# Four tiles' rests multiplied last, transposes in pairs, and a rounding shared between two engines

## The edit

The four first tiles multiply their leading parts and the weights' rests first, and x's rests last, so the order of the three products changes in every tile. W_gcnb's rest goes from GpSimd to VectorE, ahead of x's rests there, and all four `multiply_a` go behind those. The banks of the first tiles are dealt anew. Behind the first four, x's tiles are transposed two at a time. VectorE, in place of ScalarE, rounds tiles 7, 9, 11, 13 and 15. The products on zeros are 256 columns wide in place of 512 (14, 2 and 1 of them), and half as much is zeroed.

```diff
     FIRST = PRO
     HEAD = 4
     LAST = TILES - 1
-    WARM = (7, 1, 1)
+    WARM = (14, 2, 1)
     PAIRS = TILES // 2
...
         def bank_g(t):
-            return acc_e[t % 2] if 2 <= t < HEAD else acc_g[t % 2]
+            return acc_e[t] if t < 2 else acc_g[t % 2]
         def bank_e(t):
-            return acc_g[t % 2] if t < 2 else acc_e[t % 2]
+            return tr[2 + t] if t < 2 else acc_e[t % 2]
         w_sa_in = sem("w_sa_in")
         w_gcnb_in = sem("w_gcnb_in")
...
         block = ctx.enter_context(nc.Block())
+
+        def rounded_on_vector(t):
+            return t >= HEAD + 3 and t % 2 == 1
+
+        def rounded_until(t):
+            return sum(1 for u in range(t + 1) if rounded_on_vector(u) == rounded_on_vector(t))
+
         def node_tiles():
             return range(HEAD, TILES - 2)
...
                 nc.gpsimd.tensor_scalar(row[:, t % ROWS], row[:, t % ROWS], moments[:, t % ROWS, 0:1], rstd[:, t % 2],
                                         ALU.subtract, ALU.mult).then_inc(out_ready, 1)
-            pool.wait_ge(w_gcnb_hi, 1)
-            nc.gpsimd.tensor_tensor(w_lo[:, :, C_G:C_G + D], w_raw[:, :, C_G:C_G + D],
-                                    w_hi[:, :, C_G:C_G + D].bitcast(F32), ALU.subtract).then_inc(w_gcnb_lo, 1)
             pool.wait_ge(w_sa_hi, 1)
             nc.gpsimd.tensor_tensor(w_lo[:, :, 0:D], w_raw[:, :, 0:D], w_hi[:, :, 0:D].bitcast(F32),
                                     ALU.subtract).then_inc(w_sa_lo, 1)
...
                     pe.wait_ge(x_loaded[t // 2], LOADED)
                 if t >= PRO:
                     pe.wait_ge(xT_lo_ready, t - PRO + 1)
+                if HEAD + 2 <= t < HEAD + 4:
+                    pe.wait_ge(h_lo_ready, t - HEAD - 1)
                 if t == SPREAD_AT + 5:
                     pe.wait_ge(sl_spread, 1)
                 for k in range(KC):
...
                 last.then_inc(xT_tr, 1)
             def project_g(t):
-                begin_g(t)
-                end_g(t)
-
-            def begin_g(t):
-                pe.wait_ge(xT_hi_ready, t + 1)
-                if HEAD <= t < HEAD + 2:
-                    pe.wait_ge(h_lo_ready, t - HEAD + 1)
+                leading_g(t)
+                multiply_lo(bank_g(t), t, C_G, G_COLS)
+                rest_g(t)
+
+            def leading_g(t):
+                pe.wait_ge(xT_hi_vector if rounded_on_vector(t) else xT_hi_ready, rounded_until(t))
                 if t >= HEAD:
                     pe.wait_ge(y_lo_ready, t - 1)
                 if t == 0:
                     pe.wait_ge(w_gcnb_hi, 1)
                     pe.wait_ge(small_hi, 1)
                 multiply_hi(bank_g(t), xT_hi, t, C_G, G_COLS, True)
+
+            def rest_g(t):
                 pe.wait_ge(xT_lo_ready, t + 1)
-                multiply_hi(bank_g(t), xT_lo, t, C_G, G_COLS, False)
-
-            def end_g(t):
-                if t == 0:
-                    pe.wait_ge(w_gcnb_lo, 1)
-                    pe.wait_ge(gate_w_lo, 1)
-                multiply_lo(bank_g(t), t, C_G, G_COLS).then_inc(proj_g_done, 1)
+                multiply_hi(bank_g(t), xT_lo, t, C_G, G_COLS, False).then_inc(proj_g_done, 1)
             def project_e(t):
-                if t < HEAD:
-                    pe.wait_ge(y_lo_ready, t + 1)
+                if t < 2:
+                    pe.wait_ge(xT_lo_ready, t + 3)
+                elif t < HEAD:
+                    pe.wait_ge(y_lo_ready, t - 1)
                 else:
                     pe.wait_ge(h_lo_ready, t - 1)
                 if t == 0:
                     pe.wait_ge(w_sa_hi, 1)
                     pe.wait_ge(small_hi, 2)
                 multiply_hi(bank_e(t), xT_hi, t, 0, E_COLS, True)
-                multiply_hi(bank_e(t), xT_lo, t, 0, E_COLS, False)
                 if t == 0:
                     pe.wait_ge(w_sa_lo, 1)
                     pe.wait_ge(score_w_lo, 1)
-                multiply_lo(bank_e(t), t, 0, E_COLS).then_inc(proj_e_done, 1)
+                multiply_lo(bank_e(t), t, 0, E_COLS)
+                multiply_hi(bank_e(t), xT_lo, t, 0, E_COLS, False).then_inc(proj_e_done, 1)
             def multiply_hi(ps, xt, t, col, cols, first):
                 for k in range(KC):
-                    nc.tensor.matmul(ps[:, 0:cols], xt[:, t % PRO, k * P:(k + 1) * P], w_hi[:, k, col:col + cols],
-                                     start=(first and k == 0), stop=False)
+                    last = nc.tensor.matmul(ps[:, 0:cols], xt[:, t % PRO, k * P:(k + 1) * P],
+                                            w_hi[:, k, col:col + cols], start=(first and k == 0),
+                                            stop=(not first and k == KC - 1))
+                return last
             def multiply_lo(ps, t, col, cols):
                 for k in range(KC):
-                    last = nc.tensor.matmul(ps[:, 0:cols], xT_hi[:, t % PRO, k * P:(k + 1) * P],
-                                            w_lo[:, k, col:col + cols], start=False, stop=(k == KC - 1))
-                return last
+                    nc.tensor.matmul(ps[:, 0:cols], xT_hi[:, t % PRO, k * P:(k + 1) * P], w_lo[:, k, col:col + cols],
+                                     start=False, stop=False)
             def keep_busy(count):
                 for _ in range(count):
-                    nc.tensor.matmul(acc_g[1][:], e_hi[:, 0, 0:P], e_hi[:, 0, 0:4 * P], start=True, stop=True)
+                    nc.tensor.matmul(acc_g[1][:, 0:2 * P], e_hi[:, 0, 0:P], e_hi[:, 0, 0:2 * P], start=True, stop=True)
             pe.wait_ge(warm_ready, 1)
             keep_busy(WARM[0])
...
             pe.wait_ge(gate_rows_in, 2 * LOADED)
             nc.tensor.transpose(tr[3][:, 0:4 * KC], gate_rows[:], ident[0:4 * KC, 0:4 * KC]).then_inc(gate_cols_tr, 1)
             keep_busy(WARM[2])
-            begin_g(0)
-            begin_g(1)
+            leading_g(0)
+            leading_g(1)
             transpose_x(2)
-            end_g(0)
             pe.wait_ge(gate_w_lo, 1)
             transpose_x(3)
-            end_g(1)
-            project_g(2)
-            project_g(3)
+            pe.wait_ge(w_gcnb_lo, 1)
+            for t in range(2):
+                multiply_lo(bank_g(t), t, C_G, G_COLS)
+            for t in range(2, HEAD):
+                leading_g(t)
+                multiply_lo(bank_g(t), t, C_G, G_COLS)
+            for t in range(HEAD):
+                rest_g(t)
             project_e(0)
             transpose_x(4)
             project_e(1)
...
                                                score_n99[:, GT * grp + k, 0:1].broadcast_to([P, P]), ident[:])
                 last.then_inc(sl_tr, 1)
-            def node_tile(t):
+
+            def node_pair(t):
                 transpose_x(t + 2)
-                project_g(t)
-                if t == SPREAD_AT:
-                    pe.wait_ge(h_lo_ready, GT)
-                    pe.wait_ge(xT_lo_ready, t + 2)
-                    spread_sl(0)
-                project_e(t)
-
-            for t in node_tiles():
-                node_tile(t)
+                transpose_x(t + 3)
+                for u in (t, t + 1):
+                    project_g(u)
+                    if u == SPREAD_AT:
+                        pe.wait_ge(h_lo_ready, GT)
+                        pe.wait_ge(xT_lo_ready, u + 2)
+                        spread_sl(0)
+                    project_e(u)
+
+            for t in range(HEAD, TILES - 2, 2):
+                node_pair(t)
             def multiply_adj(n):
                 tile, q = n // QPT, n % QPT
...
                 if t == SPREAD_AT + 1:
                     act.wait_ge(sl_spread, 1)
                 take_y(t)
-                split_x(t + 2)
+                if not rounded_on_vector(t + 2):
+                    split_x(t + 2)
                 if t == SPREAD_AT:
                     act.wait_ge(sl_tr, 1)
                     nc.scalar.copy(sl_row[:, 0:GT * P], sl_banks[0][:, 0:GT * P]).then_inc(sl_spread, 1)
...
             split_x(1)
             act.wait_ge(w_sa_in, LOADED)
             nc.scalar.copy(w_hi[:, :, 0:D], w_raw[:, :, 0:D]).then_inc(w_sa_hi, 1)
-            split_x(2)
-            take_y(0)
-            split_x(3)
-            take_y(1)
-            take_y(2)
-            take_y(3)
+            for t in range(2, HEAD):
+                split_x(t)
+            for t in range(HEAD):
+                take_y(t)
             scale_node(0)
             take_h(0)
             split_x(4)
...
         def _(dve):
             def split_x(t):
-                dve.wait_ge(xT_hi_ready, t + 1)
+                if rounded_on_vector(t):
+                    dve.wait_ge(xT_tr, t + 1)
+                    dve.wait_ge(proj_e_done, t - PRO + 1)
+                    nc.vector.tensor_copy(xT_hi[:, t % PRO], tr[t % PRO][:, 0:D]).then_inc(xT_hi_vector, 1)
+                    dve.wait_ge(xT_hi_vector, rounded_until(t))
+                else:
+                    dve.wait_ge(xT_hi_ready, rounded_until(t))
```

(19 more changed lines are left out.)

## The program it belongs to

```python
type_sum = adj @ x
attn_a = sigmoid(concat([type_sum, x]) @ Wa.T + ba)      # attn_b with Wb, bb
attn_b = sigmoid(concat([type_sum, x]) @ Wb.T + bb)
h = x @ W_sa
scores = (h @ a_sa[0, :D])[:, None] + (h @ a_sa[0, D:])[None, :]
e = where(adj != 0, exp(-leaky_relu(scores, 0.01)), 0)
x_a = (e / (sum(e, axis=1, keepdims=True) + 1e-5)) @ h
x_b = adj @ (x @ W_gcnb) + b_gcnb
out = layernorm(x + sigmoid(attn_a * x_a + attn_b * x_b))
```

## The kernel as it stood

| what | us |
| --- | --- |
| time, median of 3 runs (194.78 to 195.20) | 195.11 |
| the profiled execution's own time | 195.09 |
| its span in the profile | 193.3 |
| TensorE products busy | 185.3 (96%) |
| VectorE busy | 159.9 (83%) |
| ScalarE busy | 143.2 (74%) |
| GpSimd busy | 53.3 (28%) |
| TensorE's waits for another engine, over the whole span: for the zeroed tile at the start | 1.4 |
| the same: for VectorE's rest of an x tile | 0.8 |

### Its profile

The page is one execution under the profiler, slowest core; times in us unless marked ns, Lnnn a source line. Parts: engine busy times, 40 slices in busy tenths (PEclk is TensorE's granted clock), DMA queues, the critical chain, the costliest instruction groups (busy, mean ns, idle before and its releaser), DMA issues.

```text
span 193.3 us, 4345 instructions
## 1 busy us (share of the span) xinstructions
PE 185.3 (96%) x1519; PEld 183.0 (95%) x1519; DVE 159.9 (83%) x454; ACT 143.2 (74%) x343; POOL 53.3 (28%) x75
## 2 busy tenths in 40 slices
PE   7899999999999999999999999999999999999980
PEld 5699999999999999999999999999999999999970
DVE  1787887889999999888888888887988888887653
ACT  2558999999979788787878787878787878642320
POOL 1620011020232606151515142424222232323131
PEclk9999999999999999999999999999999999999996
DMA  5699699969999998939694949484925000000100
GB/s 174 208 202 227 148 204 148 88 109 178 186 271 184 137 157 134 192 61 142 107 187 75 180 67 178 79 169 79 146 54 109 31 0 27 3 31 0 31 27 27
DMA packets 41398, 22.97 MB, mean 119 GB/s; under 512 B 34312, under 2 KB 39072, under 8 KB 41376
## 3 DMA queue, kind: packets, MB, share of 16 engines
q1 hardware_dynamic: 38352, 12.99, 34.6%
q0 software_dynamic: 2480, 9.18, 28.9%
q10 hardware_dynamic: 544, 0.52, 0.8%
HBM read 20.58 MB, written 2.11 MB: 117 GB/s over the span
## 4 chain that ended last, share of the span: by engine, by line
PE 94%; DVE 3%; issue 0%; POOLq 0%; ACT 0%; POOL 0%
PE acc_e L446 16%; PE acc_g L422 16%; PE acc_e L439 16%; PE acc_e L441 15%; PE acc_g L425 15%; PE acc_e L353 4%; PE acc_g L353 4%; PE acc_e L358 2%; PE acc_g L364 2%; PE tr L309 2%; PE acc_g L358 2%; DVE e_full L680 1%; PE tr L454 1%; PE acc_g L420 1%; DVE e_lo L641 0%
## 5 line engine op out<-in xcount | busy, mean ns | idle before, releaser
L422 PE MATMUL acc_g<-y,adjT 128*128 128x260 f32 x256 | 64.3, 283 | 0.0
L439 PE MATMUL acc_e<-h,e_hi 128*128 128x258 f32 x256 | 62.3, 281 | 0.0
L441 PE MATMUL acc_e<-h,e_hi 128*128 128x256 f32 x240 | 60.0, 282 | 0.0
L425 PE MATMUL acc_g<-y,adjT 128*128 128x256 f32 x240 | 59.5, 280 | 0.0
L573 ACT CAST e_hi<-e_full 128x512 fp32r<-128x512 f32 x64 | 39.7, 621 | 26.5 <-PE acc_e L446 24.9
L555 ACT ACTIVATE expo<-sl_row,score_n 128x256 f32<-128x256 f32 x112 | 50.5, 499 | 0.0
L735 DVE TENSOR_TENSOR e_lo<-e_full,e_hi 128x512 fp32r<-128x512 f32 x64 | 44.0, 687 | 7.0 <-ACT e_hi L573 6.8
L422 PEld LDWEIGHTS acc_g<-y,adjT 128*128 128x128 f32 x256 | 48.2, 188 | 0.0
L439 PEld LDWEIGHTS acc_e<-h,e_hi 128*128 128x128 f32 x256 | 47.7, 190 | 0.0
L425 PEld LDWEIGHTS acc_g<-y,adjT 128*128 128x128 f32 x240 | 45.4, 189 | 0.0
L441 PEld LDWEIGHTS acc_e<-h,e_hi 128*128 128x128 f32 x240 | 45.1, 188 | 0.0
(11 more groups left out here) (89 smaller groups left out, 226.4 us busy)
## 6 DMA issues: line engine op xcount, KB each, us to landing
adj_in<-in_adj_dram POOLq DMA_DIRECT2D x16, 512.0 KB, 6.0
x_in<-in_x_dram SPq DMA_DIRECT2D x8, 256.0 KB, 4.4
out_dram<-row SPq DMA_DIRECT2D x16, 128.0 KB, 1.7
sl_row<-sl_dram POOLq DMA_DIRECT2D x1, 768.0 KB, 7.0
w_raw<-in_L_gnn_W_gcnb_dram ACTq DMA_DIRECT2D x1, 256.0 KB, 4.0
w_raw<-in_L_gnn_W_sa_dram ACTq DMA_DIRECT2D x1, 256.0 KB, 4.2
expo<-in_L_gnn_a_sa_dram SPq DMA_DIRECT2D x1, 256.0 KB, 4.8
adj_turned<-adj_in SPq DMA_TRANSPOSE x16, 5.0
```

What stands on the lines that cost most here:

```text
L422: last = nc.tensor.matmul(ps_g[:, 0:D + 4], blk, y[:, j, HI_PASS_G], start=(j == 0), stop=(j == TILES - 1))
L425: last = nc.tensor.matmul(ps_g[:, FEAT], blk, y[:, j, LO_PASS], start=False, stop=False, skip_group_check=True)
L439: nc.tensor.matmul(ps_e[:, 0:D + 2], blk, h[:, j, HI_PASS_E], start=(j == 0), stop=False)
L441: nc.tensor.matmul(ps_e[:, FEAT], blk, h[:, j, LO_PASS], start=False, stop=False, skip_group_check=True)
```

## Forecast, written ahead of the run

TensorE, without idle time from about 11.4 us, was taken to bound the kernel; project_e(0) starting 1.1 us earlier, with perhaps 0.1 us from the shorter memset, led to 193.95 us, range 193.3 to 194.9.

## Timing with the edit

Run time stayed within half a per cent, down by 0.39%.

| | before | after |
| --- | --- | --- |
| median, us (22 runs each) | 195.08 | 194.09 |
| lowest to highest, us | 194.78 to 195.20 | 193.79 to 195.49 |
| profiled execution's own time, us | 195.09 | 194.36 |
| its span, us | 193.3 | 192.6 |

The ratio of after to before is 0.9961, with a 95% interval of 0.9952 to 0.9970: faster by 0.6 to 0.9 us. The medians lie 0.99 us apart, the means of the runs (195.04 and 194.30) 0.74: the runs after scatter more, and three of the 22 lie at 195.35 to 195.49, which the ratio counts.

A forecast was written before the change was run, and what follows sets the result against it.

The forecast's parts named there:

- Only idle time ahead of 11.4 us can be saved: Whole kernel: TensorE has no idle time from about 11.4 us on, so only its earlier losses, some 1.5 us, can be saved.
- About 1.1 us lie in the first four tiles: First four tiles: project_e(0) starts at 10.3 us, once the score weights are ready, 1.1 us earlier than 11.39.
- The score products beside GpSimd: Before project_e(0): TensorE's 0.76 us wait stems from products taking 0.90 us beside GpSimd; behind its work, 0.34 us each.
- The warm-up's 0.1 us: Kernel start: the shorter memset ahead of the warm-up may give 0.1 us more.
- VectorE at 97%: Node stage: roundings add 0.35 us to VectorE per two tiles, from 86% busy to about 97%; it should just keep up.
- The other side: First tiles and node stage: W_gcnb's rest slowed, VectorE not keeping up, 0.2 us wait per tile pair, 195.8 us; slower 0.09.

## Afterwards

### Why the prediction was right, and where its sum was off

The forecast was 193.95 us, faster, in a range from 193.3 to 194.9; measured were 194.09.

**Only idle time ahead of 11.4 us can be saved.** This held. TensorE was saturated from 11.4 us on, and in all eight kernels traced (before, after and six variants) it needs 23.14 to 23.20 us from project_e(0) to the first product with adj, where project_e(0) is tile 0's product with the second group of weight columns. Transposing in pairs was to save next to nothing and in the traces saved nothing: four transposes take 0.44 us of TensorE's time, two take 0.22.

**About 1.1 us lie in the first four tiles.** This held in kind; in the kept traces project_e(0) came 0.74 us earlier, at 10.65 in place of 11.39. Of the 4.88 us between the first real product and project_e(0), about 3.3 are work; the change made 3.86 of them. It was expected that the four rests end near 9.8 us and project_e(0) waits for the score columns until 10.3. They ended at 10.37, and it started at 10.65.

The step that missed is the path. The forecast added up VectorE's own work from 6.5 us on, beginning with W_gcnb's rest at 0.6, and left out that VectorE waits for the transposes and the rounding of tile 2. In the five traces with the new order (after and four variants) project_e(0) starts 3.30 to 3.37 us behind the transposes of tile 2. With the old warm-up put back into the kernel after, VectorE began W_gcnb's rest at 6.46 us, as the forecast had it, but then waited 0.33 us for tile 2's rounding, and project_e(0) started at 10.61:

```profile
6.46 0.68 DVE L694 TENSOR_TENSOR w_lo<-w_raw,w_hi 128x512 fp32r<-128x512 f32 x1
...
8.13 0.76 DVE L658 TENSOR_TENSOR e_lo<-tr,e_hi 128x256 fp32r<-128x256 f32 x2 [0.33 <-ACT e_hi L504]
```

With W_gcnb's rest put back on GpSimd VectorE waited 1.17 us there, and the kernel's time can't be told from that of after (194.24 us). In the kept trace of the change the two paths are nearly of one length (tile 2's rest could have begun near 8.04, by an estimate of two rests of 0.34 us each behind 7.36, and began at 8.17), so that the sum of VectorE's work came close (3.89 us from 6.76 to 10.65, where 3.8 were forecast) is in part luck. The chain that ended last, after the change, shows the order of it (start, length, what):

```profile
0.73 3.90 DMA x_in<-in_x_dram
...
7.51 0.23 PE tr L316 x2
...
7.76 0.38 ACT e_hi L504
...
8.17 0.31 DVE e_lo L658
...
8.51 0.41 DVE e_lo L658
8.93 0.33 DVE e_full L700
...
10.34 0.18 DVE w_hi L711
...
10.65 0.48 PE tr L357 x2
```

The main cause of the gain is the new order of work in the first four tiles, on TensorE above all: with x's rests put last, the transposes of tiles 2 and 3 no longer stand behind four products with rests, ScalarE rounds these tiles earlier, and VectorE reaches its score products earlier. With VectorE's new order and the new banks alone the kernel took 194.82 us (ratio 0.9985, interval 0.9976 to 0.9994). With TensorE's new order added, and what goes with it on the two other engines, it took 194.34 (0.9964, interval 0.9950 to 0.9978), which can't be told from the whole change's 0.9961. By the medians that is 0.27 us for the first two parts and 0.48 for the order; the intervals leave open which is the larger. In the traces of these two kernels tile 2 is transposed at 7.45 us in place of 8.02, the score products begin at 8.94 in place of 9.74, and project_e(0) at 10.75 in place of 11.55; the trace without the order is of that kernel's longest run, so these 0.80 us are more than the medians show. ScalarE's order has little part in them: without it tile 3's rounding began 0.49 us behind the start of its transposes, where tile 2's, with nothing ahead of it, began 0.42 behind. TensorE's order without VectorE's was not run, so what it is worth alone is open.

**The score products beside GpSimd.** The forecast took the 0.76 us wait for VectorE to come from score products that GpSimd slows, and had them at 0.34 us apiece behind GpSimd's work. That held: after the change each takes 0.41 to 0.42, one starting 0.34 to 0.35 behind the other. In the kernel before GpSimd's two rests of weights, and VectorE's second product, stood so:

```profile
6.31 1.29 POOL L275 TENSOR_TENSOR w_lo<-w_raw,w_hi 128x512 fp32r<-128x512 f32 x1 [4.76 <-ACT w_hi L530]
7.56 1.45 POOL L278 TENSOR_TENSOR w_lo<-w_raw,w_hi 128x512 fp32r<-128x512 f32 x1
```

```profile
7.81 1.49 DVE L680 CUSTOM_DVE_ANT_0 e_full<-w_raw,expo 128x256 f32<-128x256 f32 x1
```

GpSimd works from 6.31 to 9.01; the product of 1.49 us ends 0.3 us behind that, about what one takes undisturbed. The Trainium skill says in "SBUF — State Buffer", section "Who interferes with whom", that a VectorE instruction with two inputs from SBUF contends with a GpSimd instruction that reads SBUF, and that one with at most one SBUF input, outside VectorE's two-port modes, does not. The trace agrees on both: x's rest, whose other input is a bank, took 0.41 us at 6.48 beside the same GpSimd work. But to take the products away from GpSimd brought only part: put behind x's rests, with the new banks and nothing else changed, they moved the median by 0.27 us, as VectorE then waited 1.94 us for tile 2.

**The warm-up's 0.1 us.** This term was not borne out. The shorter memset does let the products on zeros start 0.26 us earlier (1.18 in place of 1.44), but the first transpose needs x's first tiles. In the trace after the change they were there only at 4.63 us, after 3.90 us of load, and TensorE waited 0.23. With the new warm-up alone the kernel before took 195.09 us, ratio 1.0004 [0.9995, 1.0013]. In the new order it is not settled: with the old warm-up put back, five runs of the kernel after took 194.61 us in the median, 0.5 more, but the intervals overlap (0.9958 to 0.9982, and 0.9952 to 0.9970), and its trace has the first transpose and project_e(0) earlier than the trace after.

**VectorE at 97%.** This was mis-sized, though it kept up. The roundings were to add 0.35 us of busy time for two tiles; they added 0.24, from 2.73 to 2.97 of 3.30 us, 90%. One rounding lasts 0.415 us, but an instruction's time in the profile overlaps its neighbour's, so busy times don't add up. That ScalarE's relief was needed to follow the earlier start is not shown: with single transposes and all roundings on ScalarE the node stage took the same 23.16 us in the trace. The runs of that kernel scatter too much to compare its time with the kernel after (193.86 to 195.51 us).

**The other side.** It was feared that W_gcnb's rest on VectorE would be slowed by GpSimd and that VectorE would hold TensorE in every pair of tiles. It took 0.68 us, as long as a difference of this size elsewhere, and TensorE waited for no engine behind project_e(0). The 195.8 us forecast for that case do not add up on their own terms: five pairs at 0.2 us on 195.1 give 196.1.

### What to carry to other kernels

When an engine waits early in a kernel and is full afterwards, look for the operation that another engine needs first and ask what stands ahead of it in the queue that issues it: here four products that needed a later result stood ahead of two tiles' transposes, and to move them behind, once VectorE had its new order, was worth more by the medians (0.48 us) than a new order on the engine that the wait was put down to, with the new banks (0.27). Freeing VectorE alone moved the wait from one product to another. An earlier start of the warm-up brought nothing to the kernel before, as the first load then set the beginning, and a wait for a load can appear as soon as the order that hid it is gone. When the time of a step is forecast from one engine's work, ask what that engine has to wait for on the way.

### What the runs showed of the hardware

The loads of x, which TensorE never waited for in the trace before, set the pace in several executions of the new order: 0.23 us for tiles 0 and 1 after the change, 0.21 and 0.40 for tiles 2 and 3 in two variants of it. From the transposes of tile 2 to the first product with adj the five kernels with the new order take 26.44 to 26.54 us, so in these traces a late load came through undiminished. It goes with the wider scatter of the runs after (193.79 to 195.49, before 194.78 to 195.20); that it is the cause of all of that is not shown.

TensorE's early products ran at different rates in different executions of the same warm-up. The two products on zeros between the first and second transposes took from 5.08 to 5.65 us (0.57) in the trace after, and from 4.85 to 5.17 (0.32) in that of the kernel with W_gcnb's rest back on GpSimd. The granted clock reads 1.00, its higher level, in both; here the rows of both, in which the clock is the third number from the end:

```profile
5.00:6.00 1.00, 1.00 (x6) 0.88 (x5) 0.00 (x0) 0.54 (x2) 0.00 (x0) 1.00 1.03 376
```

```profile
5.00:6.00 1.00, 1.00 (x7) 0.64 (x6) 0.22 (x2) 0.86 (x3) 0.00 (x0) 1.00 0.98 364
```

What decided it was not tried.
